# Expert layers of a hybrid transformer: the second half of the tokens in two pieces, and fewer unread matmuls

## The chip, the cores and the metric

One Trainium2 chip, a program on all 8 cores. Two cores share each of the four batch rows: each computes attention and the gates for all 1024 tokens of its row, and in the last expert layer the output of its own 512. The cores don't talk to each other. The metric is the device time in microseconds (us) of the slowest core, as a median of runs.

## The reference, cut to what matters

The input x has shape (4, 1024, 128). Four layers follow each other, each on a layer norm of x, each added to x: attention A, the expert layer, attention B, the expert layer again with the same weights.

```python
x = x + attn_a(layernorm(x))
x = x + ffn(layernorm(x))
x = x + attn_b(layernorm(x))      # begins with a norm of its own, gain norm_g and shift norm_b
x = x + ffn(layernorm(x))

def ffn(x):                       # H = 128, F = 512, E = 8 experts
    h = relu(einsum('bsh,oh->bso', x, gate_w1) + gate_b1)
    g = (einsum('bso,eo->bse', h, gate_w2) + gate_b2).mean(axis=1)   # one gate per row and expert
    mW1 = W1 + einsum('be,efh->bfh', g, TW1);  mb1 = b1 + g @ Tb1
    mW2 = W2 + einsum('be,ehf->bhf', g, TW2);  mb2 = b2 + g @ Tb2
    u = gelu(einsum('bsh,bfh->bsf', x, mW1) + mb1[:, None, :])
    return einsum('bsf,bhf->bsh', u, mW2) + mb2[:, None, :]
```

The gates g are a mean over all 1024 tokens of a row. So no weight can be mixed, and no token can go through its expert layer, before the last token has gone through the gate's ReLU.

## The kernel before

The tokens of a row lie in 8 tiles of 128 (`NT = 8`), and `ffn` works on two halves of 4 tiles (`H = 4`, `W = 512` columns). `ffn` runs twice: with `project=True` as the first expert layer (it starts with attention A's output projection) and with `project=False` as the last one. Each engine has its program written out by hand and meets the others at semaphores; the order in the source is the order in the engine's queue. A block ends when all engines are through.

The gate part goes by halves. VectorE takes the statistics of x and scales it (`moments`, `variance`, `scale` at L425); TensorE turns the four tiles into `psT` (`turn`, L641); ScalarE copies them to `xnT` (`copy_xn`, L562); TensorE multiplies by the gate weights into `psG` (`gate`, L646); ScalarE applies the ReLU and sums it over the tokens into a column of `hsum` (L568). Then TensorE's `expert_gates` (L661) and `gates` (L666, L667) and VectorE's `hwide` (L444) and mixer (L451) form the gates, and `mix` (L684) adds the experts to the weights in place of the psum banks where `base` (L655) has put W1 and W2. Then `up` (L696), GELU on ScalarE (L596) and `down` (L703). `unread` (L651) is a matmul whose result nobody reads; it is in TensorE's queue in several places.

At the end of the first expert layer the down projection is added to x (L485) and x is normalized twice for attention B, by halves: statistics, variance, root on ScalarE, scaling to `xn`, and a second scaling to `xq`, of which VectorE (L504) and ScalarE (L605) each make a part. TensorE turns both and ScalarE writes `xlT` (L608) and `xqT` (L612), which attention B reads.

Attention B ends in `out_b`, which multiplies the output projection tile by tile (L1983) and adds it to x (L2000) by halves. It normalizes the first half of x already; the second half is the business of the last `ffn`, behind the block boundary. In the last `ffn`, GpSimd picks the core's own half of x (L539 to L542) as soon as the block starts, and VectorE picks that half of `xnT` (`pick_mine`).

TensorE's queue in the gate part, before:

```python
for j in range(2):
    if project:
        pe.wait_ge(s["x_in"], j + 1)
    turn(xn, s["xn_ready"], j, psT, s["xn_turned"])
    if j == 0:
        base(0, 0); base(0, 1)
    else:
        unread(1)
    gate(j)
    base(1, j)
    if j == 0 and project:
        unread(2)
unread(1)
expert_gates()
```

Of the kernel before, what the change touches and what calls it, by code (L numbers as in the profile page):

```python
# [15 lines left out]
F32 = mybir.dt.float32  # L16
# [295 lines left out]

MIX_W = 32
# [18 lines left out]
def ffn(nc, t, d, to, name, project):  # L332
# [3 lines left out]
    with ExitStack() as c:  # L336
# [15 lines left out]
        hsum = sb("hsum", [P, 2], F32)  # L352
# [24 lines left out]
        def tiles(j):  # L377
            return slice(j * H, (j + 1) * H)

# [21 lines left out]
        with nc.Block() as block:  # L401
            @block.vector
            def _(dve):
# [7 lines left out]
                def moments(j):  # L411
                    for i in range(j * H, (j + 1) * H):
                        ins = v.bn_stats(stats[:, i, :], t["x"][:, 0, i, :])  # L413
                    run(ins)
                    for i in range(j * H, (j + 1) * H):
                        ins = v.bn_aggr(mv[:, i, :], stats[:, i, :])  # L416
                    run(ins)

                def variance(j, ready):
                    moments(j)  # L420
                    v.tensor_scalar(var[:, tiles(j)], mv[:, tiles(j), 1], EPS, None, ALU.add).then_inc(ready, 1)

                def scale(j, to, by, ready):
                    for i in range(j * H, (j + 1) * H):
# [29 lines left out]
                def row_gates():  # L454
                    dve.wait_ge(s["g_summed"], 1)
                    v.tensor_tensor(g[:], psG[:, 0:NE], t["gb2row"][:], ALU.add).then_inc(s["g_ready"], 1)
                    dve.wait_ge(s["gcol_summed"], 1)
                    v.tensor_scalar(gcol[:], psG[0:NE, W:W + P], t["gb2col"][:, 0:1], None, ALU.add)\
                     .then_inc(s["gcol_ready"], 1)
                    dve.wait_ge(s["g_ready"], 1)  # L460
# [8 lines left out]
                def pick_mine():  # L469

                    dve.wait_ge(s["xnT_copied"], 2)
# [14 lines left out]

                def normalize_twice(j):
# [11 lines left out]
                    if j:  # L499

                        dve.wait_ge(s["xl_ready"], 2)
# [5 lines left out]
                for j in range(done, 2):  # L507
                    if project:
                        add_projected(j)
                    variance(j, s["var_ready"])  # L510
                    normalize(j)
# [8 lines left out]
                for j in range(2):  # L520
                    add_down(j)
                    if project:
                        dve.wait_ge(s["x_done"], j + 1)
                        variance(j, s["var_b"])
                        normalize_twice(j)

            @block.gpsimd
            def _(pool):
# [16 lines left out]
                pool.wait_ge(s["xn_ready"], 2)  # L545
# [7 lines left out]
            def _(act):  # L553
# [6 lines left out]
                def copy_xn(j):  # L560
                    act.wait_ge(s["xn_turned"], j + 1)
                    a.activation(half(xnT, j), half(psT, j), ACT.Copy).then_inc(s["xnT_copied"], 1)  # L562

                def gate(j):
                    act.wait_ge(s["gated"], j + 1)
                    if j:
                        act.wait_ge(s["relu"], 1)
                    a.activation(hrelu[:], half(psG, j), ACT.Relu, bias=t["gb1"][:, 0:1],  # L568
                                 accum_out=hsum[:, j:j + 1]).then_inc(s["relu"], 1)
# [16 lines left out]
                copy_xn(1)  # L586
                gate(1)

# [9 lines left out]
                if project:  # L598
                    root(std, var, 0, s["var_b"], s["std_b"])
                    for j in range(2):  # L600
# [7 lines left out]
                        a.activation(half(t["xlT"], j), half(psT, j), ACT.Copy)  # L608
                        if j == 0:
                            root(std, var, 1, s["var_b"], s["std_b"])  # L610
                        act.wait_ge(s["xq_turned"], j + 1)
# [4 lines left out]
            def _(pe):  # L616
# [21 lines left out]
                def turn(of, ready, j, to, turned, count=None):  # L638
                    pe.wait_ge(ready, count or j + 1)
                    for i in range(j * H, (j + 1) * H):  # L640
                        ins = m.transpose(to[:, i * P:(i + 1) * P], of[:, i, :], t["identf"][:])  # L641
                    ins.then_inc(turned, 1)

                def gate(j):
                    pe.wait_ge(s["xnT_copied"], j + 1)
                    m.matmul(half(psG, j), t["gw1"][:], half(xnT, j), start=True, stop=True).then_inc(s["gated"], 1)  # L646
# [11 lines left out]
                def expert_gates():  # L658
                    for j in range(2):
                        pe.wait_ge(s["relu"], j + 1)  # L660
                        ins = m.matmul(psU[1][:, 0:1], gw2rep, hsum[:, j:j + 1], start=(j == 0), stop=(j == 1))  # L661
# [37 lines left out]
                def down(j, i):  # L699
                    at, k = (j, i) if project else divmod(i, H // 2)  # L700
# [4 lines left out]
                    if i == H - 1 or not project and i == H // 2 - 1:  # L705
# [12 lines left out]
                for j in range(2):  # L718
                    if project:
# [41 lines left out]
                if project:  # L761
                    unread(3)
                    pe.wait_ge(s["mb2_ready"], 1)
                    for j in range(2):
# [1194 lines left out]
class OutB:  # L1959
# [7 lines left out]
    def step(self, pe, i):  # L1967
# [11 lines left out]
        if i >= self.lag:  # L1979
            k = i - self.lag  # L1980
            pe.wait_ge(s["out_copied"], self.tiles + k + 1)
            for j in range(C):
                ins = m.matmul(self.psX[k // 4][:, k % 4 * P:(k % 4 + 1) * P], t["oT"][:, k % OUT_RING, j * P:(j + 1) * P],  # L1983
# [12 lines left out]
    def add(self, dve, i):  # L1996
# [3 lines left out]
        self.nc.vector.tensor_tensor(x, x, self.psX[i], ALU.add).then_inc(self.s["out_added"], 1)  # L2000


def out_b(nc, block, t, d, out):
# [33 lines left out]
    def _(dve):  # L2037
# [19 lines left out]
        out.add(dve, 1)  # L2057


def attention_b(nc, t, d):  # L2060

    with ExitStack() as c:
        for n, w in (("psM0", L), ("psM1", L), ("psS0", 512), ("psS1", 512), ("psO0", 512), ("psO1", 512)):
            t[n] = c.enter_context(nc.psum_tensor("b_" + n, [P, w], F32))
        with nc.Block() as block:
# [4 lines left out]
            banks = [t["psM0"][:, i * 512:(i + 1) * 512] for i in range(2)]  # L2070
# [241 lines left out]
```

## Time and profile before

| what | us |
|---|---|
| median of 3 runs | 577.72 (577.71 to 579.13) |
| the profiled execution | 577.5 |
| span of its slowest core | 575.7 |
| spans of its eight cores | 572.2 to 575.7 |

| engine | busy us | share of the span |
|---|---|---|
| TensorE, matmuls | 535.0 | 93% |
| VectorE | 435.3 | 76% |
| ScalarE | 416.6 | 72% |
| GpSimd | 280.6 | 49% |

Times in the trace count from the first instruction of the core; the slowest core is core 1. The first expert layer runs from 210.1 to 256.4 on it, attention B behind it until 552.07, and the last expert layer to the end. The shares are means over stages with quite different limits: in attention one engine is nearly always full, in the expert layers' gate part five short steps wait for each other. For such a part the timeline tells more than the shares: which instruction starts right after which one of another engine has ended.

In the profile PE is TensorE's matmuls and PEld its weight loads, DVE is VectorE, ACT ScalarE, POOL GpSimd. A matmul in float32 shows as two instructions.

### The profile page before, as it was taken

What the parts mean: (1) busy time and instruction counts of PE and PEld (TensorE: products, weight loads), DVE (VectorE), ACT (ScalarE), POOL (GpSimd) and SP (SyncE); (2) the same over time, 40 slices, a digit from 0 to 9 for tenths busy, and PEclk for the clock granted to TensorE, in tenths of its full rate; (3) what the DMA queues carried; (4) which work ended last, traced back from release to release, by engine and by line L of the source; (5) the groups of instructions that cost most, each with busy time, mean ns of one, the idle gap of its engine ahead of it and who ended that gap; (6) DMA issues with size and microseconds to landing.
All of it is one profiled execution on the core that took longest, in us unless ns stands there. A gap on an engine that the chain in (4) does not pass through costs nothing. (4 is left out here: it accounts for less than half of the span.)

```text
span 575.7 us, 16583 instructions; the slowest of 8 cores (572.2 to 575.7 us)
## 1 busy us (share of the span) xinstructions
PE 535.0 (93%) x6603; PEld 339.5 (59%) x6603; DVE 435.3 (76%) x781; ACT 416.6 (72%) x827; POOL 280.6 (49%) x387
## 2 busy tenths in 40 slices
PE   3999999999999998999889999998989899999987
PEld 2433333333333345674456898895459688989864
DVE  4599999999999115159986998966986799896361
ACT  2607998898899833448855889896995488989742
POOL 5124645755664530107834566663880356656130
PEclk9999999999999999999987999998999799999999
DMA  4422112211201029004540000002144000000440
GB/s 114 153 53 65 36 17 50 68 42 44 66 3 45 3 75 330 35 1 96 129 114 18 3 3 4 4 3 65 30 122 110 2 4 4 3 4 3 146 149 19
DMA packets 30301, 32.17 MB, mean 56 GB/s; under 512 B 7309, under 2 KB 24983, under 8 KB 29599
## 3 DMA queue, kind: packets, MB, share of 16 engines
q1 hardware_dynamic: 30057, 30.91, 19.6%
q8 instruction: 54, 0.88, 0.7%
q10 hardware_dynamic: 168, 0.20, 0.2%
q14 instruction: 22, 0.18, 0.1%
HBM read 21.73 MB, written 1.84 MB: 41 GB/s over the span
## 5 line engine op out<-in xcount | busy, mean ns | idle before, releaser
L992 ACT ACTIVATE aa_prob<-aa_psS 128x512 f32<-128x512 f32 x256 | 138.8, 597 | 20.7 <-PE aa_psS L1085 17.8
L1006 DVE TENSOR_REDUCE aa_mx<-aa_psM 128x2 f32<-128x1024 f32 x128 | 148.4, 1217 | 4.7 <-PE aa_psM L1093 4.5
L1871 ACT ACTIVATE tb_hi<-b_psS 128x512 f16<-128x512 f32 x144 | 88.1, 612 | 31.2 <-PE b_psS L1765 25.8
L1923 POOL TENSOR_TENSOR tb_lo<-tb_full,tb_hi 128x512 f16<-128x512 f32 x64 | 73.9, 1157 | 71.2 <-ACT tb_full L1871 70.5
L1398 DVE TENSOR_REDUCE tb_nm<-b_psM 128x1 f32<-128x512 f32 (+7 forms) x128 | 92.0, 751 | 11.6 <-PE b_psM L1375 10.3
L1764 PE MATMUL b_psS<-tb_qa,tb_ka 128*128 128x128 f16 x576 | 89.6, 222 | 2.4 <-DMA tb_qb<-tb_turned 0.6
L1765 PE MATMUL b_psS<-tb_qb,tb_kb 94*128 94x128 f16 x576 | 89.3, 222 | 0.0
L1871 ACT ACTIVATE tb_full<-b_psS 128x512 f32<-128x512 f32 x144 | 88.3, 613 | 0.0
L1085 PE MATMUL aa_psS<-aa_q,aa_k 51*128 51x512 bf16 x256 | 80.6, 382 | 4.5 <-ACT aa_prob L992 3.6
L1093 PE MATMUL aa_psM<-aa_k,aa_q 48*128 48x512 bf16 x256 | 72.8, 382 | 0.0
L1944 DVE TENSOR_TENSOR tb_lo<-tb_full,tb_hi 128x512 f16<-128x512 f32 x80 | 56.0, 700 | 17.6 <-ACT tb_full L1871 17.1
L1799 PE MATMUL b_psO<-tb_v,tb_hi 128*128 128x65 f16 x576 | 66.5, 194 | 0.9 <-POOL tb_lo L1923 0.9
L1801 PE MATMUL b_psO<-tb_v,tb_lo 128*128 128x65 f16 x576 | 66.7, 194 | 0.0
L1800 PE MATMUL b_psO<-tb_v,tb_hi 128*128 128x64 f16 x576 | 66.4, 192 | 0.0
L940 POOL TENSOR_TENSOR aa_prob<-aa_prob,aa_near 128x256 f32<-128x256 f32 x64 | 46.5, 732 | 37.3 <-ACT aa_prob L992 37.3
L1764 PEld LDWEIGHTS b_psS<-tb_qa,tb_ka 128*128 128x128 f16 x576 | 55.7, 99 | 5.6 <-ACT tb_full L1871 3.5
L1765 PEld LDWEIGHTS b_psS<-tb_qb,tb_kb 94*128 94x128 f16 x576 | 57.1, 99 | 0.3 <-issue 0.3
L1799 PEld LDWEIGHTS b_psO<-tb_v,tb_hi 128*128 128x128 f16 x576 | 54.2, 98 | 4.5 <-ACT tb_full L1871 1.0
L1373 PE MATMUL b_psM<-tb_kc,tb_qb 91*128 91x512 f16 x192 | 51.7, 342 | 2.6 <-DVE tb_nm L1398 1.4
L1800 PEld LDWEIGHTS b_psO<-tb_v,tb_hi 128*128 128x128 f16 x576 | 53.0, 98 | 0.8 <-issue 0.3
L1801 PEld LDWEIGHTS b_psO<-tb_v,tb_lo 128*128 128x128 f16 x576 | 53.0, 97 | 0.0
L1085 PEld LDWEIGHTS aa_psS<-aa_q,aa_k 51*128 51x128 bf16 x256 | 17.1, 94 | 44.6 <-ACT aa_prob L992 37.4
(266 smaller groups left out, 1095.6 us busy)
## 6 DMA issues: line engine op xcount, KB each, us to landing
tw<-in_tw_dram SPq DMA_DIRECT2D x2, 2048.0 KB, 13.3
perm<-in_perm_dram SPq DMA_DIRECT2D x8, 256.0 KB, 2.9
tb_kb<-tb_ka SPq DMA_DIRECT2D x8, 256.0 KB, 3.8
tb_ka<-tb_ka SPq DMA_DIRECT2D x8, 256.0 KB, 3.7
tb_qa<-in_tw_dram SPq DMA_DIRECT2D x1, 2048.0 KB, 10.4
tb_ka<-in_tw_dram SPq DMA_DIRECT2D x1, 2048.0 KB, 15.7
parts<-pa_parts SPq DMA_DIRECT2D x3, 512.0 KB, 2.9
tb_qb<-tb_qa SPq DMA_DIRECT2D x6, 256.0 KB, 3.2
```

The costliest lines, as they stand in the source:

```text
L992: nc.scalar.activation(prob[:, g % RING, h, :], psS[n % 3][:], ACT.Exp).then_inc(exp_done, 1)
L1006: v.tensor_reduce(mx[:, part, :, tile], buffer_of(("max", u))[:].rearrange("p (h q) -> p h q", h=2), AX.X, ALU.max, negate=True).then_inc( ...
L1085: mm.matmul(psS[n % 3][:], head(k, rows[h], i * 2 + h, kb * P, (kb + 1) * P), head(q, rows[h], i * 2 + h, half * 512, half * 512 + 512), s ...
L1093: return mm.matmul(buffer_of(("max", u))[:, h * 512:h * 512 + 512], head(q, qk_rows[h], p * 2 + h, qb * P, (qb + 1) * P), head(k, qk_rows[ ...
L1398: ins = v.tensor_reduce(nm[:, q:q + 1], M[:, col:col + (q + 1) * P], AX.X, ALU.max, negate=True)
L1764: m.matmul(out, row("ka", P, n, *keys), row("qa", P, n, *queries), start=True, stop=False)
L1765: ins = m.matmul(out, row("kb", B_ROWS, n, *keys), row("qb", B_ROWS, n, *queries), start=False, stop=(q != kb))
L1799: m.matmul(out, hi[:, r, cols], v1, start=False, stop=False, skip_group_check=True)
L1800: m.matmul(out[:, 0:DB], hi[:, r, cols], v2, start=False, stop=False, skip_group_check=True)
L1801: ins = m.matmul(out, lo[:, r, cols], v1, start=False, stop=(q == kb), skip_group_check=True)
L1871: a.activation(to[:, r, :], psS[(par + u) % 2][:], ACT.Exp).then_inc(s["exp_done"], 1)
L1923: p.tensor_tensor(lo[:, r, :], full[:, r, :], hi[:, r, :], ALU.subtract).then_inc(s["lo_pool"], 1)
```

## The change

The eight tiles go in three pieces, `PIECES = ((0, 4), (4, 6), (6, 8))`: the first half as before, the second half as two pieces of two tiles.

- Scaling, turning, copying, gate matmul and ReLU go by pieces. `hsum` has three columns, `expert_gates` three matmuls. The factor 1/L moves from `hwide` to the two sums after it.
- TensorE's queue in the gate part: both pieces of the second half are turned and gated one after the other, and both `base(1, ...)` stand behind the last gate matmul, where there was one in front of the second turn. One `unread` between turn and gate goes.
- The second down projection goes into the psum banks in the other order and is added to x in two pieces, each with its statistics.
- At the end of the first expert layer the two unread matmuls between the turn of xn and of xq in the second half go, and two of the four behind them.
- `out_b` adds two tiles, takes their statistics, and adds the other two; the last `ffn` takes the statistics of those alone.
- In the last `ffn` GpSimd's picks wait for the last ReLU.

```diff
+PIECES = ((0, NT // 2), (NT // 2, 3 * NT // 4), (3 * NT // 4, NT))
...
+        def wide(x, p):
+            return x[:, PIECES[p][0] * P:PIECES[p][1] * P]
+        def turned_at(p):
+            return (psT[:, 0:W], psT[:, W:W + W // 2], psT[:, W // 2:W])[p]
+        def gated_at(p):
+            return (psG[:, 0:W], psG[:, W:W + W // 2], psG[:, 0:W // 2])[p]
...
                 def normalize(j):
                     dve.wait_ge(s["std_ready"], j + 1)
                     run(v.reciprocal(rstd[:, tiles(j)], std[:, tiles(j)]))
-                    scale(j, xn, rstd, s["xn_ready"])
+                    for p in range(j, 2 * j + 1):
+                        scale(p, xn, rstd, s["xn_ready"])
...
-                    dve.wait_ge(s["relu"], 2)
-                    v.tensor_scalar(hwide[:], hsum[:, 0:1].broadcast_to([P, P]), hsum[:, 1:2], 1.0 / L,
-                                    ALU.add, ALU.mult).then_inc(s["hwide"], 1)
+                    dve.wait_ge(s["relu"], len(PIECES))
+                    v.scalar_tensor_tensor(out=hwide[:], in0=hsum[:, 0:1].broadcast_to([P, P]), scalar=hsum[:, 1:2],
+                                           in1=hsum[:, 2:3].broadcast_to([P, P]), op0=ALU.add, op1=ALU.add)\
+                     .then_inc(s["hwide"], 1)
...
+                def add_down_piece(p):
+                    a, z = PIECES[p]
+                    dve.wait_ge(s["mb2_added"], 2)
+                    dve.wait_ge(s["down"], p + 1)
+                    x = t["x"][:, 0, a:z, :]
+                    v.tensor_tensor(x, x, psD[p % 2][:, 0:W // 2].rearrange("p (t e) -> p t e", e=D), ALU.add)\
+                     .then_inc(s["x_done"], 1)
+                    dve.wait_ge(s["x_done"], p + 1)
+                    moments(a, z)
...
                     if j:
-                        dve.wait_ge(s["xl_ready"], 2)
+                        scale(2, xn, rstd, s["xl_ready"])
+                        dve.wait_ge(s["xl_ready"], 3)
                         dve.wait_ge(s["scale_q"], 2)
...
+                    pool.wait_ge(s["relu"], len(PIECES))
                     p.tensor_scalar(xmine, x_of(0), t["pick"][:, 0:1], None, ALU.mult).then_inc(s["x_picked"], 1)
...
                 gate(0)
                 copy_xn(1)
+                copy_xn(2)
                 gate(1)
+                gate(2)
...
-                for j in range(2):
-                    if project:
-                        pe.wait_ge(s["x_in"], j + 1)
-                    turn(xn, s["xn_ready"], j, psT, s["xn_turned"])
-                    if j == 0:
-                        base(0, 0)
-                        base(0, 1)
-                    else:
-                        unread(1)
-                    gate(j)
-                    base(1, j)
-                    if j == 0 and project:
-                        unread(2)
+                turn_piece(xn, s["xn_ready"], 0, s["xn_turned"])
+                base(0, 0)
+                base(0, 1)
+                gate(0)
+                if project:
+                    unread(2)
+                    pe.wait_ge(s["x_in"], 2)
+                turn_piece(xn, s["xn_ready"], 1, s["xn_turned"])
+                turn_piece(xn, s["xn_ready"], 2, s["xn_turned"])
+                gate(1)
+                gate(2)
+                base(1, 0)
+                base(1, 1)
                 unread(1)
                 expert_gates()
...
                 if project:
                     unread(3)
                     pe.wait_ge(s["mb2_ready"], 1)
-                    for j in range(2):
-                        turn(xn, s["xl_ready"], j, psT, s["xl_turned"])
-                        unread(2)
-                        turn(xq, s["xq_ready"], j, psG, s["xq_turned"], 1 + 2 * j)
-                        unread(4)
+                    turn_piece(xn, s["xl_ready"], 0, s["xl_turned"])
+                    unread(2)
+                    turn(xq, s["xq_ready"], 0, H, psG[:, 0:W], s["xq_turned"], 1)
+                    unread(4)
+                    turn_piece(xn, s["xl_ready"], 1, s["xl_turned"])
+                    turn_piece(xn, s["xl_ready"], 2, s["xl_turned"])
+                    turn(xq, s["xq_ready"], H, NT, psG[:, W:L], s["xq_turned"], 3)
+                    unread(2)
...
-        out.add(dve, 1)
+        out.add_piece(dve, 1).then_inc(f["norm_step"], 1)
+        dve.wait_ge(f["norm_step"], 4)
+        for i in range(*PIECES[1]):
+            ins = v.bn_stats(stats[:, i, :], t["x"][:, 0, i, :])
+        ins.then_inc(f["norm_step"], 1)
+        dve.wait_ge(f["norm_step"], 5)
+        for i in range(*PIECES[1]):
+            v.bn_aggr(mv[:, i, :], stats[:, i, :])
+        out.add_piece(dve, 2).then_inc(s["out_added"], 1)
```

## Rows read from the trace of the kernel before

**Rows 1.** The profile's page, its first line: spans of the cores.

```profile
span 575.7 us, 16583 instructions; the slowest of 8 cores (572.2 to 575.7 us)
```

**Rows 2.** Timeline, f1's gate part: start, duration, engine, line, operation, tiles, count.

```profile
222.83 1.11 DVE L425 TENSOR_SCALAR f_xn<-x,norm_mv,norm_rstd 128x128 f32<-128x128 f32 x4
...
224.09 0.63 PE L641 MATMUL f_psT<-identf,f_xn 128*128 128x128 f32 x4 [0.52 <-DVE f_xn L425]
224.75 0.60 ACT L562 ACTIVATE f_xnT<-f_psT 128x512 f32<-128x512 f32 x1 [1.50 <-PE f_psT L641]
...
226.56 0.69 ACT L568 ACTIVATE f_hrelu<-f_psG,gb 128x512 f32<-128x512 f32 x1 [1.22 <-PE f_psG L646]
226.79 0.59 PE L651 MATMUL f_psU<-w,identf 128*128 128x256 f32 x2
227.01 0.68 PEld L661 LDWEIGHTS f_psU<-f_hsum,gmix 128*128 128x128 f32 x4
...
227.23 0.55 PE L661 MATMUL f_psU<-f_hsum,gmix 128*128 128x1 f32 x4
```

**Rows 3.** Timeline, end of attention B and f2's gate part, all engines.

```profile
549.32 1.11 DVE L2055 TENSOR_SCALAR xlT<-x,norm_mv,norm_rstd 128x128 f32<-128x128 f32 x4
...
552.07 0.63 PE L641 MATMUL f_psT<-identf,xlT 128*128 128x128 f32 x4 [1.04 <-PEq L2065]
...
554.05 1.71 DVE L425 TENSOR_SCALAR xlT<-x,norm_mv,norm_rstd 128x128 f32<-128x128 f32 x4
...
555.13 0.19 ACT L568 ACTIVATION_READ_ACCUMULATOR f_hrelu<-f_psG,gb 128x1 f32 x1
...
560.00 1.93 PE L684 MATMUL f_psD<-tb_qa,f_mixer 128*32 128x256 f32 x32
```

**Rows 4.** Single lines: duration in ns, minimum, median, maximum, then first and last start.

```profile
L592 ACT ACTIVATE f_mw<-f_psD x4: 384/384/385, 229.4 to 562.0; 128x256 f32<-128x256 f32 x4
...
L425 DVE TENSOR_SCALAR f_xn<-x,norm_mv,norm_rstd x16: 338/340/347, 218.4 to 252.0; 128x128 f32<-128x128 f32 x16
...
L1944 DVE TENSOR_TENSOR tb_lo<-tb_full,tb_hi x80: 677/691/909, 312.4 to 538.3; 128x512 f16<-128x512 f32 x80
```

**Rows 5.** Timeline, the end of f1 and the start of attention B.

```profile
241.79 5.52 PE L703 MATMUL f_psD<-f_mw,f_u 128*128 128x128 f32 x48
...
248.13 0.65 DVE L485 TENSOR_TENSOR x<-x,f_psD 128x512 f32<-128x512 f32 x1
248.82 0.87 DVE L413 BATCH_NORM_STATS2 norm_stats<-x 128x6 f32<-128x128 f32 x4
249.72 0.38 DVE L416 BATCH_NORM_AGGREGATE norm_mv<-norm_stats 128x2 f32<-128x6 f32 x4
...
253.78 0.60 PE L641 MATMUL f_psG<-identf,f_xq 128*128 128x128 f32 x4
254.22 1.89 PE L651 MATMUL f_psU<-w,identf 128*128 128x256 f32 x8
254.42 0.78 ACT L612 ACTIVATE xqT<-f_psG,wb_norm_b,wb_norm_g 128x512 f32<-128x512 f32 x1 [0.69 <-PE f_psG L641]
256.41 1.10 PE L1435 MATMUL b_psM<-wb_big,xqT 128*128 128x512 f32 x2 [0.30 <-PEq L401]
```

**Rows 6.** Timeline, GpSimd beside VectorE: in f2, and once in attention B.

```profile
554.04 1.57 POOL L540 TENSOR_SCALAR f_xother<-x,wb_pick 128x512 f32<-128x512 f32 x1
...
385.87 2.28 POOL L1923 TENSOR_TENSOR tb_lo<-tb_full,tb_hi 128x512 f16<-128x512 f32 x2 [1.14 <-ACT tb_full L1871]
...
387.78 1.67 DVE L1944 TENSOR_TENSOR tb_lo<-tb_full,tb_hi 128x512 f16<-128x512 f32 x2 [0.20 <-ACT tb_full L1871]
```

**Rows 7.** Busy time by stretch: length, PE, PEld, DVE, ACT, POOL, clock, DMA, GB/s.

```profile
445.00:450.00 5.00, 3.43 (x97) 2.65 (x94) 2.71 (x6) 0.25 (x3) 0.81 (x4) 0.90 0.02 5
450.00:455.00 5.00, 4.75 (x33) 3.69 (x34) 3.13 (x5) 2.17 (x4) 1.15 (x1) 0.50 0.00 0
...
552.00:560.00 8.00, 6.81 (x33) 4.55 (x34) 5.18 (x19) 3.85 (x8) 4.70 (x4) 1.00 0.15 61
```

More of the change, by code:

```diff
@@ L351, in ffn @@
         hrelu = sb("hrelu", [P, W], F32)
[L352 removed]
+        hsum = sb("hsum", [P, len(PIECES)], F32)
         hwide = sb("hwide", [P, P], F32)
@@ L409, in run, with moments @@
                     dve.wait_ge(s["step"], st.after(ins))
-                def moments(j):
-                    for i in range(j * H, (j + 1) * H):
+                def moments(a, z):
+                    for i in range(a, z):
                         ins = v.bn_stats(stats[:, i, :], t["x"][:, 0, i, :])
                     run(ins)
-                    for i in range(j * H, (j + 1) * H):
+                    for i in range(a, z):
                         ins = v.bn_aggr(mv[:, i, :], stats[:, i, :])
@@ L419, in variance, with scale @@
                 def variance(j, ready):
-                    moments(j)
                     v.tensor_scalar(var[:, tiles(j)], mv[:, tiles(j), 1], EPS, None, ALU.add).then_inc(ready, 1)
-                def scale(j, to, by, ready):
-                    for i in range(j * H, (j + 1) * H):
+                def scale(p, to, by, ready):
+                    for i in range(*PIECES[p]):
                         ins = v.tensor_scalar(to[:, i, :], t["x"][:, 0, i, :], mv[:, i, 0:1], by[:, i:i + 1],
@@ L558, in root, with copy_xn, gate @@
                     a.activation(to[:, tiles(j)], of[:, tiles(j)], ACT.Sqrt).then_inc(rooted, 1)
[L560 to L569, printed above, removed]
+                def copy_xn(p):
+                    act.wait_ge(s["xn_turned"], p + 1)
+                    a.activation(wide(xnT, p), turned_at(p), ACT.Copy).then_inc(s["xnT_copied"], 1)
+                def gate(p):
+                    act.wait_ge(s["gated"], p + 1)
+                    if p:
+                        act.wait_ge(s["relu"], p)
+                    a.activation(hrelu[:, 0:gated_at(p).shape[1]], gated_at(p), ACT.Relu, bias=t["gb1"][:, 0:1],
+                                 accum_out=hsum[:, p:p + 1]).then_inc(s["relu"], 1)
                 if project:
@@ L636, in project_out, with turn, turn_piece, gate @@
                     ins.then_inc(s["projected"], 1)
[L638 to L641, printed above, removed]
+                def turn(of, ready, a, z, to, turned, count):
+                    pe.wait_ge(ready, count)
+                    for i in range(a, z):
+                        ins = m.transpose(to[:, (i - a) * P:(i - a + 1) * P], of[:, i, :], t["identf"][:])
                     ins.then_inc(turned, 1)
-                def gate(j):
-                    pe.wait_ge(s["xnT_copied"], j + 1)
-                    m.matmul(half(psG, j), t["gw1"][:], half(xnT, j), start=True, stop=True).then_inc(s["gated"], 1)
+                def turn_piece(of, ready, p, turned):
+                    turn(of, ready, *PIECES[p], turned_at(p), turned, p + 1)
+                def gate(p):
+                    pe.wait_ge(s["xnT_copied"], p + 1)
+                    if p == 2:
+                        pe.wait_ge(s["relu"], 1)
+                    m.matmul(gated_at(p), t["gw1"][:], wide(xnT, p), start=True, stop=True).then_inc(s["gated"], 1)
                 def unread(n):
@@ L658, in expert_gates @@
                 def expert_gates():
-                    for j in range(2):
-                        pe.wait_ge(s["relu"], j + 1)
-                        ins = m.matmul(psU[1][:, 0:1], gw2rep, hsum[:, j:j + 1], start=(j == 0), stop=(j == 1))
+                    for p in range(3):
+                        pe.wait_ge(s["relu"], p + 1)
+                        ins = m.matmul(psU[1][:, 0:1], gw2rep, hsum[:, p:p + 1], start=(p == 0), stop=(p == 2))
                     ins.then_inc(s["expert_summed"], 1)
@@ L699, in down @@
                 def down(j, i):
-                    at, k = (j, i) if project else divmod(i, H // 2)
+                    at, k = (0, i) if project and j == 0 else divmod(i, H // 2)
+                    if project and j:
+                        at = 1 - at
+                        if at == 0:
+                            pe.wait_ge(s["x_done"], 1)
                     out = psD[at][:, k * P:(k + 1) * P]
@@ L704, in down @@
                                        start=(f == 0), stop=(f == FB - 1))
-                    if i == H - 1 or not project and i == H // 2 - 1:
+                    if i == H - 1 or (j or not project) and i == H // 2 - 1:
                         ins.then_inc(s["down"], 1)
@@ L2000, in add, with add_piece @@
         self.nc.vector.tensor_tensor(x, x, self.psX[i], ALU.add).then_inc(self.s["out_added"], 1)
+    def add_piece(self, dve, p):
+        a, z = PIECES[p]
+        dve.wait_ge(self.s["out_ready"], self.tiles + z)
+        x = self.t["x"][:, 0, a:z, :].rearrange("p t e -> p (t e)")
+        return self.nc.vector.tensor_tensor(x, x, self.psX[p][:, 0:(z - a) * P], ALU.add)
 def out_b(nc, block, t, d, out):
@@ L2069, in attention_b @@
                 attend_b(nc, block, t, hf, last_out)
-            banks = [t["psM0"][:, i * 512:(i + 1) * 512] for i in range(2)]
+            banks = [t["psM0"][:, i * 512:(i + 1) * 512] for i in range(2)] + [t["psM1"][:, 0:512]]
             out_b(nc, block, t, d, OutB(nc, t, 1, 1, [t["psS0"], t["psS1"]], banks, OUT_LAG))
```

41 lines of the change are left out of this document (28 added, 13 removed).

## The prediction

> **What bounds the kernel now.** I read the views in this order. First the spans: 575.7 us on the slowest core, 572.2 on the fastest [rows 1]. The same program with the same shapes thus spreads by 3.5 us over the cores, which is more than this change can be worth, so the change must be priced on the chain of its own stages and not on a total. Call the two expert layers f1 (the first) and f2 (the last). Both stand on the path of every core: f2 ends the program, and f1 ends in a block boundary, after which TensorE starts attention B 0.30 us behind its last matmul of f1 [rows 5]. A microsecond taken out of either layer leaves the span, unless something behind it takes it back.
>
> Second, the gate part of f1. The second half of the tokens is one chain: VectorE scales four tiles (1.11 us from 222.83), TensorE turns them (224.09), ScalarE copies them (0.60 from 224.75), then gate matmul, ReLU with its accumulator (226.56 to 227.34), and the expert gates (227.23, whose second pair needs that ReLU) [rows 2]. Third, the same chain at the end of attention B and in f2, to the mixing at 560.00 [rows 3]; there GpSimd picks x beside VectorE's scaling [rows 6]. Fourth, the end of f1: the turn of xq starts at 253.78, its copy to xqT is over at 255.20, but eight instructions of unread matmuls run from 254.22 to 256.11 and they hold the boundary, not ScalarE [rows 5].
>
> **The change, part by part.** *(a) Gate part of f1.* One scaling takes 0.34 us and four take 1.11 [rows 2, 4], so each further one costs 0.257: two are ready after 0.60, at 223.43, the others at 223.94 as now. Transposes start 0.15 behind, as now, and four take 0.63 [rows 2]; I estimate two at 0.38 (half, and half of a start). Piece one is turned by 223.96 and copied by 224.38, since ScalarE's copy of 256 columns takes 0.38 [rows 4]. Piece two: turned 224.09 to 224.47, copied by 224.88. Its gate matmul starts at 224.93, and TensorE goes on 0.43 later (a pair of 256 columns: 226.79 to 227.23 [rows 2]), at 225.36. A ReLU of 256 columns is 0.48 (0.69 less the 0.21 by which a copy gets cheaper from 512 columns to 256 [rows 2, 4]) and 0.1 for what its accumulator adds; by a wait the second follows the first: they end at 225.63 and 226.22, against 227.34 now. That is 1.1 earlier. But both base matmuls of the second mixing and an unread pair now stand behind gate(2) in TensorE's queue. Three pairs of 0.43 carry it to 226.65: the fillers are late next, not the ReLU. The expert gates now start at 227.23, so 0.58 earlier, but they become three pairs: six weight loads of 0.17 instead of four (0.68 for four [rows 2]), 0.34 more. **Net 0.24 us.** It would be 0.6 if the third pair cost nothing, and 0 if the fillers ran 0.25 longer.
>
> *(b) The rest of f1.* The second down projection writes the banks in the other order, and its third tile waits for the first addition to x. TensorE does a tile each 0.92 (48 instructions, six tiles, 5.52 from 241.79 [rows 5]): the first half is complete at 243.63, the addition 0.7 later, and the third tile starts at 245.5. No wait. VectorE now adds, takes statistics and aggregates twice on two tiles: additions twice 0.42 (my estimate: half of 0.65, and a start of 0.1), statistics twice 0.48 for 0.87, aggregation twice 0.23 for 0.38, 0.03 for each new wait [rows 5]. Its four steps from 248.13 give the variance's start at 250.57, not 250.1: **0.43 later**. Scaling then starts at 251.69; the first two tiles are out at 252.29, the last two at 252.9, VectorE's part of xq at 253.45. Now TensorE reaches xq only at 253.78, behind two unread matmuls that the change takes out [rows 5]. It will turn xq from 253.6 to 254.2, and ScalarE will write xqT until 255.02 (0.78 [rows 5]). Behind it stand two unread matmuls instead of four: issued from 254.04, over at 255.07. The boundary moves from 256.11 to 255.07: **1.04 us gained**, nearly all by the shorter row of unread matmuls. The slip of 0.43 is hidden by the two that went from ahead of xq; without that cover it would be paid in full. SP and GpSimd issue nothing new here.
>
> *(c) End of attention B.* VectorE adds and aggregates tiles 4 and 5 while TensorE makes 6 and 7. It is free at 550.43 [rows 3]. Addition 0.42, statistics 0.48, aggregation 0.23 and addition 0.42 bring it to 552.0; now its one addition must end near 551.75, a boundary of 0.3 (as in [rows 5]) ahead of f2's first matmul at 552.07 [rows 3]. **0.25 later** for a boundary on which every engine of f2 waits.
>
> *(d) Gate part of f2.* All starts 0.25 later than 552.07 [rows 3]. VectorE has statistics of two tiles left; with the square root the scaling starts at 553.93. GpSimd's pick now waits for the last ReLU, so four scalings take 1.11 as in f1 and not 1.71 [rows 2, 3, 6]: out at 554.53 and 555.04, against 555.76. But ScalarE's ReLU(0), over at 555.32 now [rows 3], is over at 555.57 and stands ahead of copy(1): copies by 555.97 and 556.26, gate(2) at 556.45, three fillers until 558.17, expert gates over by 559.06, mixer 559.18 to 559.47, mixing at **559.53** in place of 560.00. The ReLUs end at 557.81; pick_mine, two operations of VectorE on 512 columns, starts at 556.28 and is through by 557.7 at 0.7 each. Both are ahead of the fillers' end. Net **0.47**, (c) included.
>
> *(e) GpSimd moved.* The picks (three operations of up to 1.57 [rows 6]) now start at 557.9 and lie beside hwide, the mixer, g and the bias sums on VectorE. They end by 562.6. What stands behind them in GpSimd's queue needs mb2, which comes after both mixings of 1.93 [rows 3], so not before 563.4: it costs nothing, and 0.8 of cover is left at least. What can cost is the mixer, with two operands in SBUF (mask and maskb). No row shows this pair of operations. Nearest rows: beside the same GpSimd operation four scalings lost 0.60 together, 0.15 each, and GpSimd nothing [rows 2, 3, 6]. So the mixer loses between 0 and 0.60, and a gain is excluded, as GpSimd is idle there now; I take **0.20**, near the 0.15 of one scaling. The bias sums wait for no TensorE step until the first GELU, behind mixing and bias matmuls.
>
> A rule that speaks against this move: the Trainium skill, SBUF — State Buffer, section "Who interferes with whom", says that a VectorE instruction with two SBUF inputs and a GpSimd instruction that reads SBUF shut each other out for the whole instruction. By that rule (e) would cost what the second rival says. The rows of attention B told there agree; the scalings beside the pick got on with less than a whole instruction's wait.
>
> **The sum.** 0.24 + 1.04 + 0.47 - 0.20 = 1.55 us. The profiled execution took 577.5 (its span of 575.7 and 1.8 around it), the median is 577.72. I take the gain off the median: 576.17; with the mixer free, 575.97. I say 576.1. A measurement of this kernel can tell about 0.3%, 1.7 us, from no change, so the forecast lies at that very edge.
>
> **The rivals.** *1. Attention B adds to the gain.* TensorE's granted clock is at its lower level (1.2 GHz) in places: 0.50 over 450 to 455, after 0.90 over 445 to 450 [rows 7]. All that follows f1 comes 1.3 us earlier, and these stretches can fall otherwise; they are one reason why the cores spread by 3.5 us [rows 1]. If the slowest core gets a third of that spread back, the time is 576.1 - 1.2 = 574.9. Nothing in the profile says which way it goes.
>
> *2. GpSimd holds the mixer.* For it: VectorE's subtraction of two SBUF operands in attention B has a median of 0.69 and a maximum of 0.91 [rows 4]. The one that began at 387.78 ran, with its follower, 1.67, while GpSimd's operations ended at 388.15 [rows 6]: it ended 0.54 after GpSimd, as if it had waited for its end. Here hwide and the pick are released by the same ReLU. If hwide goes first, GpSimd's two picks run from 558.1 to 561.2. If the mixer, due at 559.18, waits for the first, it loses 0.5, which is inside the bounds above. If it waits for both, mixing starts at 561.5, 1.5 later than now, and f2 loses what f1 won: 577.72 - 1.28 + 1.5 = 577.9. Against it: [rows 3], where scalings got through beside one GpSimd operation.
>
> *3. Less comes out of the two tails.* If each of VectorE's pieces costs 0.3 more than I took, xqT ends at 255.6 and the boundary gains 0.5, not 1.04; if the fillers also come out 0.25 longer, (a) gives nothing: 577.72 - 0.5 - 0.27 = 577.0. The change would then not do what it says, since the pieces would only add operations. For it: VectorE has no gap from 248.13 to the variance. Against it: each duration has a row.
>
> *4. Slower: the clock falls with the fillers gone.* TensorE was busy 3.43 of 5.00 us over 445 to 450, where its clock fell [rows 7]. At the end of f1 it will be busy 4.3 of 5.2 us, with gaps between 252 and 253.6 (it had next to none). If that brings the lower clock into the projection of attention B, for 7 us (around 450 it was low for 5.0 and 1.0 us [rows 7]), work of 3.5 us takes 7: 576.1 + 3.5 = 579.6. It decides from a low stretch of 6.7 us on. Against it: in f2 6.81 of 8.00 us busy left the clock at 1.00 [rows 7], nearly the same share.
>
> **How the numbers follow.** Forecast: 0.50; its own range is 575.4 to 576.9, with (a) from 0.0 to 0.6 and the mixer from 0 to 0.6; 0.28 of it lies beyond 0.3% and 0.22 within. Rival 1: 0.17, faster. Rivals 2 and 3: 0.13 each, within 0.3%. Rival 4: 0.07, slower. Together faster 0.45, same 0.48, slower 0.07. The range leaves out rival 4 and the outer part of rival 1: 574.2 to 577.9.
>
> **What would show it.** In the changed profile: attention B's first matmul 1.3 us sooner after f1's first instruction; the boundary 0.3 behind the second unread pair; the ReLU of f1 done before three filler pairs are; in f2 scalings of 1.11 and the expert gates behind fillers again; the mixer at 0.29 or stretched. I am wrong if TensorE shows a gap ahead of the expert gates, if xqT ends well after the unread matmuls, if the mixer takes over 0.9, or if attention B changes by more than both layers together.

## The result and the profile after

| | before | changed |
|---|---|---|
| median of 22 runs, us | 578.64 | 576.13 |
| ratio, 95% interval | | 0.9957 (0.9947 to 0.9967) |
| f1, first matmul to attention B's first (cores at full clock) | 46.28 | 44.82 |
| end of attention B: addition of x's first half to f2's first matmul | 5.45 | 5.58 |
| f2, first matmul to last addition | 20.97 | 20.07 |

The changed kernel is faster by 0.43%, 2.5 us. The absolute time lies on the forecast (576.13 for 576.1), but that is partly luck: the three runs shown ahead of the prediction had a median of 577.72, the 22 runs have one of 578.64. The forecast was a gain of 1.55 us, and what came is 2.5, faster by more than 0.3%, for which I had given 0.45. The 2.5 is itself a sum of gains and a loss: as will be seen, the stages gave more than was priced, attention B gave something, and a lowered clock on cores 4 to 7 took some of it away.

The stage lengths in the table are read on core 1 in both profiles, and agree to 0.05 us on all cores whose granted clock was 1.00 in the stage; in some executions, those of the experiments too, several cores had a lowered clock, so that stage lengths and not totals are compared below. In the profile after it is cores 4 to 7, whose f1 took 45.5 to 45.8. It is not that execution alone: in the 19 runs of the changed kernel on which the ratio rests, cores 4 to 7 had a mean clock of 0.968 to 0.981 and cores 0 to 3 one of 0.982 to 0.988. The slowest core was always one of 4 to 7, by a median of 1.8 us over the slowest of 0 to 3, so the metric reads cores 4 to 7 here. The slowest of cores 0 to 3 had a median span of 572.2 us; in the profile before it was 575.7. Of the kernel before only that one execution has its cores on record, and there cores 4 to 7 had 0.982 to 0.985.

The view of the cores of the changed kernel, with two of its rows from each die, and its page's first lines:

```profile
core 1: 571.2 us, clock 0.984
core 2: 569.5 us, clock 0.988
...
core 4: 573.9 us, clock 0.971
core 5: 574.9 us, clock 0.971
```

```profile
span 574.9 us, 16589 instructions; the slowest of 8 cores (569.5 to 574.9 us)
...
PE 537.5 (93%) x6599; PEld 341.2 (59%) x6599; DVE 435.6 (76%) x783; ACT 418.0 (73%) x834; POOL 280.7 (49%) x387
```

TensorE's share is 93% as before: nothing of the gain can be read from shares.

The gate part of f1 after, core 1, timeline (f1's first matmul is at 209.37 here and was at 210.13 before, so 0.76 is to be added for a comparison with [rows 2]):

```profile
222.07 1.12 DVE L437 TENSOR_SCALAR f_xn<-x,norm_mv,norm_rstd 128x128 f32<-128x128 f32 x4
...
223.27 0.83 ACT L598 ACTIVATE f_xnT<-f_psT 128x256 f32<-128x256 f32 x2 [0.78 <-PE f_psT L682]
223.70 1.15 PE L693 MATMUL f_psG<-f_xnT,gw 128*128 128x256 f32 x4
...
224.69 1.03 PE L702 MATMUL f_psT<-w,identf 128*128 128x256 f32 x4
225.47 0.19 ACT L604 ACTIVATION_READ_ACCUMULATOR f_hrelu<-f_psG,gb 128x1 f32 x1
225.55 0.59 PE L698 MATMUL f_psU<-w,identf 128*128 128x256 f32 x2
225.77 0.85 PEld L708 LDWEIGHTS f_psU<-f_hsum,gmix 128*128 128x128 f32 x6
...
225.99 0.72 PE L708 MATMUL f_psU<-f_hsum,gmix 128*128 128x1 f32 x6
...
227.16 1.93 PE L731 MATMUL f_psD<-tw,f_mixer 128*32 128x256 f32 x32
```

The last accumulator is read by 225.66, and TensorE only gets to the expert gates at 225.99, straight from base and unread matmuls without a gap. The mixing starts 17.79 after f1's first matmul; it was 18.12 (228.25 on the clock of [rows 2]). The end of f1, for [rows 5]:

```profile
251.83 0.48 DVE L530 TENSOR_SCALAR f_xq<-f_xn,f_rstd 128x128 f32<-128x128 f32 x2
...
252.37 0.65 PE L682 MATMUL f_psG<-identf,f_xq 128*128 128x128 f32 x4
252.86 1.03 PE L698 MATMUL f_psU<-w,identf 128*128 128x256 f32 x4
253.06 0.78 ACT L653 ACTIVATE xqT<-f_psG,wb_norm_b,wb_norm_g 128x512 f32<-128x512 f32 x1 [0.35 <-PE f_psG L682]
254.19 1.10 PE L1489 MATMUL b_psM<-wb_big,xqT 128*128 128x512 f32 x2 [0.30 <-PEq L414]
```

xqT ends at 253.84 and the second unread pair at 253.89: the two are nearly level now, and attention B's first matmul comes 0.30 after the later one. The gate part of f2, for [rows 3, 6], core 1:

```profile
548.48 0.63 PE L682 MATMUL f_psT<-identf,xlT 128*128 128x128 f32 x4 [1.17 <-PEq L2137]
...
550.08 1.12 DVE L437 TENSOR_SCALAR xlT<-x,norm_mv,norm_rstd 128x128 f32<-128x128 f32 x4
...
554.11 1.73 POOL L575 TENSOR_SCALAR f_xmine<-x,wb_pick 128x512 f32<-128x512 f32 x1 [5.31 <-ACT f_hrelu L604]
...
554.33 0.72 PE L708 MATMUL f_psU<-f_hsum,gmix 128*128 128x1 f32 x6
...
555.16 0.29 DVE L465 SCALAR_TENSOR_TENSOR f_mixer<-gmix,f_psU,f_maskb 128x64 f32<-128x64 f32 x1 [0.75 <-PE f_psU L708]
555.50 1.93 PE L731 MATMUL f_psD<-tb_qa,f_mixer 128*32 128x256 f32 x32
...
555.83 1.57 POOL L576 TENSOR_SCALAR f_xother<-x,wb_pick 128x512 f32<-128x512 f32 x1
...
555.90 0.65 DVE L492 TENSOR_TENSOR f_gb<-tb,f_g 128x32 f32<-128x32 f32 x1
```

Scaling takes 1.12, not 1.71, beside an idle GpSimd. The mixer ran in 0.29 in the middle of GpSimd's first pick, no longer than before, while the bias product that began 0.07 behind the second pick took 0.65 instead of 0.17. The mixing starts 7.02 after f2's first matmul (7.93 before).

### The profile page after: what moved, and what is told of

Its sections match the earlier page's. It is cut to its first block and busy times, and to the rows that moved or that the text cites. A ratio compares the mean times of both kernels' runs of the same rounds, so it can differ in the third digit from the quotient of the medians.

```text
span 574.9 us, 16589 instructions; the slowest of 8 cores (569.5 to 574.9 us)
## 1 busy us (share of the span) xinstructions
PE 537.5 (93%) x6599; PEld 341.2 (59%) x6599; DVE 435.6 (76%) x783; ACT 418.0 (73%) x834; POOL 280.7 (49%) x387
```

## The experiments

Each was made to tell apart what holds one of these places. Lengths are f1 and f2 as in the table.

**1. The tail's unread matmuls alone.** The kernel before, with

```diff
-                        unread(2)
+                        unread(0 if j else 2)
                         turn(xq, s["xq_ready"], j, psG, s["xq_turned"], 1 + 2 * j)
-                        unread(4)
+                        unread(2 if j else 4)
```

> The kernel before, with one thing of the change: at the end of f1, in the second half, no unread matmuls between the turn of xn and that of xq, and two instead of four behind it. f1 is measured from its first matmul to the first matmul of attention B: 46.28 us before, 44.82 with the whole change. Theory (the row of unread matmuls is what counted in the tail, the pieces are no help there): xq is there at 253.24 and turned at once, xqT ends at 254.7, and f1 takes 44.9, a gain of 1.4, more than the 1.13 that the whole change won in its tail. Rival (VectorE's pieces let the tail end earlier): xq and xqT stay where they were and f1 takes 45.4 (0.86 for two pairs).

f1 took 44.98 to 45.00 on all eight cores. The end of f1, core 1 (first matmul at 209.23):

```profile
251.66 0.70 ACT L605 ACTIVATE f_xq<-f_xn,f_rstd 128x128 f32<-128x128 f32 x2 [0.96 <-DVE f_rstd L498]
...
252.41 0.66 PE L641 MATMUL f_psG<-identf,f_xq 128*128 128x128 f32 x4 [0.22 <-ACT f_xq L605]
252.90 1.03 PE L651 MATMUL f_psU<-w,identf 128*128 128x256 f32 x4
254.23 1.10 PE L1435 MATMUL b_psM<-wb_big,xqT 128*128 128x512 f32 x2 [0.30 <-PEq L401]
```

With nothing changed but how many unread matmuls are queued, f1 gains 1.28 of the 1.46 us that the whole change gives it. That is more than the change's own tail gives (1.13): taken together, its pieces cost 0.15 there. Experiment 3 takes that net apart.

**2. Four unread matmuls again behind the last turn** of the changed kernel: `unread(2)` to `unread(4)`.

> The changed kernel with four unread matmuls behind the last turn, as before. Theory: TensorE holds the boundary alone, f1 takes 44.82 + 0.86 = 45.7. Rival: ScalarE's xqT holds it, which ended 0.05 ahead of TensorE in the changed kernel; then the two extra pairs cost less than 0.4 and f1 takes under 45.2.

f1 took 45.66 to 45.69: 0.86 more, the full price of two pairs. TensorE alone held the boundary again.

**3. The tail's addition and statistics in one piece.** The changed kernel with

```diff
-                    add_down_piece(1)
-                    add_down_piece(2)
+                    add_down(1)
+                    dve.wait_ge(s["x_done"], 2)
+                    moments(H, NT)
```

and the down projection's banks in the old order.

> The changed kernel, but the second half of the down projection is added and its statistics taken in one piece of four tiles again (scaling and turning stay in pieces). Theory: the pieces cost VectorE 0.45 us ahead of the variance and nothing hides that any more, so f1 takes 44.4 in place of 44.82. Rival: the pieces start early enough to be hidden, f1 stays at 44.8.

f1 took 44.33: 0.48 gained by taking this part of the change back. Core 2, first matmul at 208.52:

```profile
246.16 0.65 DVE L500 TENSOR_TENSOR x<-x,f_psD 128x512 f32<-128x512 f32 x1
...
250.07 0.69 ACT L644 ACTIVATE f_xq<-f_xn,f_rstd 128x128 f32<-128x128 f32 x2 [0.45 <-DVE f_rstd L523]
250.50 0.48 DVE L530 TENSOR_SCALAR f_xq<-f_xn,f_rstd 128x128 f32<-128x128 f32 x2
```

VectorE's xq is over 42.46 after the first matmul, where it was 42.94 with the pieces. So the 0.43 by which the pieces make the variance late stopped being hidden the moment the unread matmuls ahead of xq went: the prediction had the two effects in one sum and the net was positive, but the second is a loss.

Set against experiment 1 this run shows one more thing. Both have the short row of unread matmuls and whole additions; they differ by the gate part (0.33) and by the scaling and turning in pieces, which stay here. With the 0.33 taken off, TensorE still begins the turn of xq 0.33 sooner (42.52 after the first matmul for 43.18), and f1 is 44.33 + 0.33 = 44.66 for 44.99. The reciprocal that xq needs now stands between the two pairs of scalings and no longer behind all four: ScalarE's part of xq starts 1.90 after the variance, where it was 2.41. So of the tail's 1.13, 1.28 are the unread matmuls, 0.33 come from scaling in pieces, and 0.48 are lost by adding in pieces.

**4. The end of attention B in one piece.** The changed kernel with `out.add(dve, 1)` in place of the two `add_piece` and their statistics, and `moments(H, NT)` in f2.

> The changed kernel, but the end of attention B adds the second half of x in one piece as before, and f2 takes the statistics of all four tiles. Theory: ScalarE's first ReLU stands ahead of the copies in f2, so the scaling has 0.4 us of room: f2 (first matmul to last addition) stays at 20.07, and the boundary comes 0.12 earlier (from the last group of output projections to f2's first matmul 3.89, not 4.01). Rival: the pieces at the end of attention B are worth their price, f2 takes 20.4 or more.

From the addition of the first half to f2's first matmul it took 5.45 or 5.46, 0.12 less; f2 took 20.11, 0.04 more. The two tiles' statistics that were moved out of f2 are worth 0.04 us there and cost 0.12. In f2, core 2:

```profile
557.84 0.63 PE L682 MATMUL f_psT<-identf,xlT 128*128 128x128 f32 x4 [1.04 <-PEq L2129]
...
559.81 1.11 DVE L437 TENSOR_SCALAR xlT<-x,norm_mv,norm_rstd 128x128 f32<-128x128 f32 x4
...
560.90 0.19 ACT L604 ACTIVATION_READ_ACCUMULATOR f_hrelu<-f_psG,gb 128x1 f32 x1
```

The scaling is over at 560.92, 3.08 after f2's first matmul, where it was 2.72 with the pieces; ScalarE reads the first half's accumulator until 561.09, and what it copies of the second half stands behind that. So 0.36 of VectorE's time costs 0.04: the rest lies in ScalarE's shadow.

**5. One filler fewer ahead of the expert gates.** The changed kernel with

```diff
                 base(1, 0)
                 base(1, 1)
-                unread(1)
                 expert_gates()
```

> The changed kernel without the unread matmul between the last base matmul and the expert gates, in both layers. Theory (the fillers, not the ReLU, hold the expert gates: in f1 the last accumulator is read at 225.66 and the gates start at 225.99): both layers gain 0.35 to 0.43, f1 takes 44.4 and f2 19.65. Rival (the weight loads of three pairs or the way over hwide hold the mixing): under 0.1 each.

f1 took 44.38 and f2 19.66 (all eight cores within 0.02): 0.44 and 0.41 gained. Core 1:

```profile
225.59 0.19 ACT L604 ACTIVATION_READ_ACCUMULATOR f_hrelu<-f_psG,gb 128x1 f32 x1
...
225.68 0.72 PE L708 MATMUL f_psU<-f_hsum,gmix 128*128 128x1 f32 x6
...
226.85 1.93 PE L731 MATMUL f_psD<-tw,f_mixer 128*32 128x256 f32 x32
```

The last accumulator is read by 225.78, and the third pair's first load starts at 226.01. The 0.23 between them is less than one more filler pair (0.43), so little is left to gain there. The fillers did hold the gates, in both layers, and the weight loads did not.

**6. GpSimd's picks early again.** The changed kernel without `pool.wait_ge(s["relu"], len(PIECES))`.

> The changed kernel, GpSimd's picks in f2 start with the block again. Theory (the move pays through the scaling): four scalings take 1.7 again, 1.12 now, the last piece is turned 0.5 later, of which ScalarE's ReLU hides some 0.2; f2 takes 20.4. Rival (ScalarE is late anyway): f2 stays at 20.07. A second rival (the picks beside hwide and mixer cost more than they save): f2 under 20.0.

f2 took 20.07 on seven cores, 20.12 on core 1. My theory fell here. Core 0:

```profile
549.28 1.42 DVE L437 TENSOR_SCALAR xlT<-x,norm_mv,norm_rstd 128x128 f32<-128x128 f32 x4
549.64 1.61 POOL L575 TENSOR_SCALAR f_xother<-x,wb_pick 128x512 f32<-128x512 f32 x1
...
550.74 0.19 ACT L603 ACTIVATION_READ_ACCUMULATOR f_hrelu<-f_psG,gb 128x1 f32 x1
550.83 0.79 ACT L597 ACTIVATE f_xnT<-f_psT 128x256 f32<-128x256 f32 x2
...
551.65 1.23 DVE L487 TENSOR_SCALAR f_mine<-f_xnT,wb_pick 128x512 f32<-128x512 f32 x1 [0.95 <-ACT f_xnT L597]
...
553.59 0.35 DVE L457 SCALAR_TENSOR_TENSOR f_hwide<-f_hsum 128x128 f32<-128x128 f32 x1
```

The scaling is slower (1.42 for 1.12) and so is VectorE's pick (1.23 for 0.49), and neither matters. The scaling ends at 550.70, ahead of ScalarE's accumulator (550.93); the two copies are through 0.15 later than in the changed kernel, but the second gate matmul has to follow the first in TensorE's queue anyway. VectorE's picks do make hwide late: it starts 5.92 after f2's first matmul (at 547.67), where it was 5.57. That costs nothing either, as the matmuls that read hwide stand behind the expert gates in TensorE's queue and start 6.44 after it, where it was 6.43. Moving GpSimd's work is worth nothing by itself in the changed kernel; in the kernel before, where the scaling ended after ScalarE's accumulator (555.76 and 555.32), it was not tried.

**7. GpSimd's first pick beside the mixer.** The changed kernel, the wait above replaced by `pool.wait_ge(s["expert_summed"], 1)`.

> The changed kernel, GpSimd's picks in f2 wait for the expert gates' sum, which releases the mixer too. In the changed kernel the first pick began 1.05 us ahead of the mixer, which took 0.29, while the bias product that began 0.07 behind the second pick took 0.65 in place of 0.17. Theory (a pick shuts VectorE's two-operand work out only in its first 0.7 us or so): now mixer or bias product begins in that stretch; the mixer takes up to 0.8 if GpSimd is first, and f2 up to 20.6; if VectorE is first, mixer 0.29 and f2 20.07. Rival (the mixer can't be held at all): 0.29 and 20.07 with GpSimd's pick starting first.

f2 took 20.52 to 20.54 on seven cores and 20.07 on core 4. Core 1, then core 4:

```profile
556.48 0.75 DVE L465 SCALAR_TENSOR_TENSOR f_mixer<-gmix,f_psU,f_maskb 128x64 f32<-128x64 f32 x1 [0.75 <-PE f_psU L708]
...
556.47 1.57 POOL L575 TENSOR_SCALAR f_xmine<-x,wb_pick 128x512 f32<-128x512 f32 x1 [6.34 <-PE f_psU L708]
...
554.12 0.29 DVE L465 SCALAR_TENSOR_TENSOR f_mixer<-gmix,f_psU,f_maskb 128x64 f32<-128x64 f32 x1 [0.75 <-PE f_psU L708]
...
554.11 1.66 POOL L575 TENSOR_SCALAR f_xmine<-x,wb_pick 128x512 f32<-128x512 f32 x1 [6.34 <-PE f_psU L708]
```

By the profile GpSimd's pick starts first on every core, by 0.01 or 0.02 us, which is too close to tell who got in first. On seven cores the mixer took 0.46 longer, and the whole layer with it; on core 4 it took its 0.29 and GpSimd's pick was 0.09 longer, as if the mixer had got in first there. On the seven the mixer was through 0.81 ahead of the pick's end, so a pick shuts the mixer out for its first part only.

**8. Three edits together:** those of 3, 4 and 5 in the changed kernel.

> The changed kernel with three of the edits at once: no unread matmul ahead of the expert gates, the tail's second half added in one piece, the end of attention B added in one piece. Theory: f1 44.0, f2 19.65, boundary 0.12 earlier: 1.35 us less than the changed kernel, 3.6 less than before, ratio 0.9938 against before. Rival: each edit only moves the wait, f1 and f2 stay within 0.3 of the changed kernel and the ratio is 0.996.

f1 took 43.91, the boundary at the end of attention B came at 5.45, and f2 took 19.68: 0.91, 0.13 and 0.39 less than the changed kernel, 1.43 together, as the single edits add up (0.48 + 0.44, 0.12, 0.41 - 0.04, together 1.41). The ratio of 0.9938 that was expected can't be read: seven of its eight runs took 583.9 to 586.4 us. The lowest took 572.29 us, and the two lowest of the kernel before on that chip 578.32 and 579.04. The stages say 3.7 us less than before; the rest of those 6 us rests on one execution against two.

One question was left untried: attention B itself. It has no edit but its end, yet it took 295.58 to 297.02 us on seven cores before (293.15 on the eighth), and 293.15 to 295.28 on cores 0 to 3 of the changed kernel. A stretch of attention B on core 1, before and then after, 25 to 34 us and 34 to 39 us behind its first matmul (columns as in [rows 7]):

```profile
281.41:290.41 9.00, 6.90 (x54) 3.57 (x51) 8.51 (x16) 7.34 (x15) 7.69 (x7) 1.00 0.47 117
290.41:295.41 5.00, 4.16 (x27) 2.44 (x26) 4.19 (x8) 2.34 (x3) 1.66 (x3) 0.66 0.82 204
```

```profile
279.19:288.19 9.00, 6.89 (x54) 3.57 (x51) 8.51 (x16) 7.34 (x15) 7.68 (x7) 1.00 0.47 117
288.19:293.19 5.00, 3.23 (x34) 1.99 (x32) 4.21 (x8) 3.24 (x4) 1.67 (x3) 1.00 0.81 201
```

The work ahead is the same to the digit (6.90 and 6.89 of 9.00 busy), and then the clock falls to the lower level in one and stays in the other. Core 1's other low stretches of attention B have the same lengths in both, and its attention B took 1.37 us less (294.29 for 295.66).

Is this the chance of single executions? The kept traces say that it hardly is. A low stretch of 3.4 us, 35 to 42 us behind attention B's first matmul, was there on seven of eight cores before. In the traces with the shortened row of unread matmuls, on 42 cores whose clock had not fallen earlier in attention B, it was there twice (once in experiment 5, once in 6); two of the 42 are of experiment 1, whose only edit is that row, and neither had it. (Of the four cores of the changed kernel's profile whose clock had fallen earlier, two had it.) An earlier start of attention B by itself doesn't sort them: core 2 of the kernel before began it at 253.48 and had the stretch, cores 3 and 7 of experiment 7 began it at 254.7 and 254.8 and had it not. That it goes with the shorter row of unread matmuls is likely, then, but the kernel before was profiled once, and the changed kernel with those matmuls back (experiment 2) had its clock lowered through attention B on every core, so the cause stays open.

## Why the prediction was right or wrong, by its own steps

The chain of each stage was read rightly, and most waits fell where the prediction put them; every term of the sum came out 0.09 to 0.20 better than priced, one credit was given to the wrong cause, and the likeliest class was missed.

- **(a), 0.24.** Measured 0.33. The fillers are late next, as forecast, and not the ReLU: experiment 5 shows it. The mis-sized term is the weight loads: six took 0.85, not 1.02. I divided the 0.68 of four by four, but that holds two other things: the first load stands 0.21 ahead of the second, behind the last filler, and the third waited some 0.05 for the ReLU (its accumulator is read by 227.34). What one more load costs is 0.11, as the starts of the single loads show, before and then after:

```profile
227.39 0.30 PEld L661 LDWEIGHTS f_psU<-f_hsum,gmix 128*128 128x128 f32 x2
...
225.99 0.30 PEld L708 LDWEIGHTS f_psU<-f_hsum,gmix 128*128 128x128 f32 x2
```

  Each 0.30 is two loads of 0.19 that start 0.11 apart. So the third pair cost 0.17 and not 0.34; the expert gates started 0.10 later than forecast, and the net of the two is the 0.09.
- **(b), 1.04.** Measured 1.13. VectorE's variance came 0.44 later against the rest, for 0.43; the last pair of scalings overlapped the reciprocal, which gave 0.1. That the unread matmuls carry nearly all is shown by experiments 1 and 2 (1.28 by themselves). "The slip of 0.43 is hidden by the two that went from ahead of xq" was wrong in this form: with them gone nothing hides it, and experiment 3 gets 0.48 back. The net was in the sum all the same. So was the 0.33 that scaling in pieces gives (experiments 1 and 3), which the prediction nowhere names.
- **(c), 0.25 lost.** Measured 0.13 (5.58 for 5.45). Both piece additions began 0.08 before the operation ahead of them had ended, an overlap that the sum had left out.
- **(d), 0.72 without (c).** f2 gained 0.90, its first 7.02 us being 0.91 shorter. The 0.18 more is again the weight loads, 0.17 of it. The step that failed is the credit to GpSimd: "GpSimd's pick now waits for the last ReLU, so four scalings take 1.11", true (1.12), but by experiment 6 worth nothing, since ScalarE's first ReLU stands in front of both copies. The prediction had named that ReLU in the next sentence and did not draw the conclusion that the scaling had room.
- **(e), 0.20 lost.** Measured 0: the mixer took 0.29. The pair can collide, for 0.46, as experiment 7 shows; that is inside the bounds of 0 to 0.60. In the changed kernel the mixer comes 1.05 us into the first pick, after the part that, by experiment 7, can hold it. One value from inside a range stood for a matter of timing.
- **The sum, 1.55.** The stages give 0.33 + 1.13 + 0.90 - 0.13 = 2.23 us, and the runs 2.5 (0.9957 of 578.6), with 1.9 to 3.1 as the interval. The stages' 2.23 lies inside it. That the two come so close is partly luck, as two things outside the sum work against each other: attention B took less on cores 0 to 3 (rival 1), and cores 4 to 7, which the metric reads, had a lowered clock (rival 4). Of the 0.68 by which the stages beat the sum, 0.26 are weight loads (0.09 and 0.17), 0.20 the mixer, 0.12 the end of attention B, 0.09 the overlap in (b).
- **The rivals.** *2* is ruled out by the mixer's 0.29 here. The Trainium skill, SBUF — State Buffer, section "SBUF: two separate sides", has the one that starts first shut the other out for the whole instruction. Experiment 7 agrees that the pair can hold each other up, but not on the length: the mixer ended 0.81 before GpSimd's pick did, so the measurement decides. *3* was wrong, each piece cost what it was said to. *4* did not show on cores 0 to 3: over the first 7.8 us of attention B the clock was 1.00 on core 1, in 7.80 busy. On cores 4 to 7 it did fall, to 0.81, from 6 to 8 us into attention B on and for 5 to 9 us, as here on core 4:

```profile
262.00:267.00 5.00, 4.54 (x23) 2.22 (x22) 4.93 (x11) 4.24 (x9) 4.01 (x4) 0.81 0.28 72
```

  That is the place and nearly the length that rival 4 names, but hardly its cause: the same cores had 0.81 over 240 to 250 too (core 4 was busy 10.00 of 10.00 there), ahead of the matmuls that went, and the kernels of experiments 5 and 7, with the same shortened row, had neither stretch on any core. Whether the change has any part in it is open, as the kernel before has its cores on record for one execution only. *1* is likely and not settled: attention B took 1.4 to 3.6 us less on cores 0 to 3 than on the same cores before, and the low stretch told of above had gone there.
- **The signs.** Attention B's first matmul came 1.46 sooner after f1's first, for 1.3. One of the signs of being wrong did appear, on single cores: attention B took 3.59 us less on core 2 and 2.72 more on core 6, which is over both layers together (1.46 + 0.90 = 2.36), and by 1.37 to 1.80 less on cores 0, 1 and 3 (the others of cores 4 to 7 took 0.3 to 0.7 more). The sum holds nothing of that.
- **The chances.** 0.45 on faster and 0.48 on the same: it was faster, with its interval clear of 0.3%. The sizes all missed to one side because I took the slow end of each unmeasured duration (loads at the mean spacing of four, mixer held, piece additions with no overlap).

## What to carry to other kernels

When fillers keep TensorE busy, look at what each of them stands in front of: two pairs too many at a block's end cost 0.86 us here, and one pair ahead of the gates 0.4 in each layer. Splitting a step in pieces pays where the next engine is idle or where another engine's input can slip in between the pieces (scaling in pieces, 0.33), and costs where it only adds operations (adding in pieces, 0.48); before splitting (or moving a rival engine's work out of the way) look up whether that next engine has something else in front, as ScalarE's ReLU here. And when two operations of VectorE and GpSimd can collide, ask at which moment of the longer one the shorter begins, rather than taking a mean.

## What the runs showed of the hardware that was not expected

A GpSimd `tensor_scalar` of 128x512 that takes 1.57 us held back a VectorE operation with two SBUF operands only if that began in its first part: by 0.46 at a start 0.01 behind it (seven cores of experiment 7), 0.48 at 0.07 behind, nothing at 1.05 behind. Where between 0.07 and 1.05 that part ends was not measured. Two operations released by one event within 0.02 us can come out differently from core to core of one execution (seven cores to one). A float32 weight load of 128x128 with nothing to wait for starts 0.11 behind the one before it. And TensorE's granted clock can fall or stay after the same work, at 6.9 of 9.0 us busy; one such stretch went with 1.37 us on core 1, more than half of what the stages of this change give.
